# Masking the score pass of a causal attention by spare contraction rows and GpSimd selects instead of mask matmuls

## The edit

Both stacks grow from 98 to 128 partitions. The 30 spare rows hold constants, repeated in each block of 128 columns: row r of the key stack is -1e30 in the columns from 5(r - 97) on, row r of the query stack is 1 in the five columns from 5(r - 98) on and 0 elsewhere. So one matmul of 128 rows masks a diagonal block, but for the triangles inside the 5x5 blocks of the diagonal. What is right of the diagonal block is a second matmul of the old 98 rows. After the exponentials GpSimd sets the upper triangle of the diagonal blocks in `prob` to 0 by `affine_select`, 4 selects of 128x512 in a group, and each `pv` piece waits for its own select (`zeroed`). The constants are made once by GpSimd in two tiles of 128x128, and VectorE copies them into the stacks in four copies and then fills the rows of ones, after the evacuation of the weights. The maxima now go through three banks, the scores through two.

```diff
--- before.py
+++ after.py
@@ -36,6 +36,7 @@
 
 STACK = 6 * HD
 ROWS = STACK + 2
+SUB = 5
 
 
 MAX_UNITS = [(0, 0, 4), (1, 0, 2), (1, 2, 2)] + [(i, h, 1) for i in (2, 3) for h in range(GH)]
@@ -45,9 +46,21 @@
 for _h in (0, 2):
     SC_UNITS += [(_h, 1, (0,)), (_h, 1, (1, 3)), (_h + 1, 1, (0,)), (_h + 1, 1, (1, 3)), (_h, 2, (2,))]
 NSC = len(SC_UNITS)
-SC_BANK = [0, 1, 2, 0, 1, 2, 0, 1, 2, 1]
-
-SC_BEFORE = [6 - NSC, 9 - NSC, 8 - NSC, 0, 1, 2, 3, 4, 5, 7]
+MASK_ORDER = [0, 1, 3, 2]
+MASKED_AFTER = {7: (0,), 8: (1, 3), 9: (2,)}
+SC_BANK = [k % 2 for k in range(NSC)]
+
+SC_BEFORE = [k - 2 for k in range(NSC)]
+
+
+def max_at(gr, k):
+
+    return (gr * NMAX + k) % 3
+
+
+def max_ahead(gr, k):
+
+    return 1 if gr == 0 and k < 2 else 2
 
 PWIDTH = [T - P * j for j in range(NT)]
 POFF = [0, 512, 1024, 896]
@@ -144,7 +157,7 @@
             return ctx.enter_context(nc.sbuf_tensor(name, shape, dt))
 
         bank = [stack.enter_context(nc.psum_tensor(f"bank{i}", [P, 512], F32)) for i in range(8)]
-        max_bank, sc_bank, pv_bank, job_bank = bank[0:2], bank[2:5], bank[5], bank[6:8]
+        max_bank, sc_bank, pv_bank, job_bank = bank[0:3], bank[3:5], bank[5], bank[6:8]
 
 
         q_dram = nc.dram_tensor("q_parts", [BATCH, 3, GROUPS, HD * GH, T], BF16, kind="Internal").ap()
@@ -172,7 +185,6 @@
     mask_qk = sb(ctx, "mask_qk", [P, P], BF16)
     causal = sb(ctx, "causal", [P, T], F32)
     masked = sb(ctx, "masked", [P, 2, T], F32)
-    mask_kq = sb(ctx, "mask_kq", [P, P], BF16)
 
     wT = {n: sb(ctx, f"{n}T", [P, 2, NH2, D], BF16) for n in ("wq", "wk", "wv", "wo")}
     gwT = sb(ctx, "gwT", [P, NH2, 32], F32)
@@ -188,8 +200,9 @@
     cT = sb(ctx, "cT", [P, 2, NH2, T], BF16)
     parts = {"q": sb(ctx, "q_sb", [P, 3, NH2, T], BF16), "k": sb(ctx, "k_sb", [P, 3, NH2, T], BF16)}
     rest = sb(ctx, "rest", [P, 2, T], F32)
-    qs = sb(ctx, "qs", [ROWS, GROUPS, GH, T], BF16)
-    ks = sb(ctx, "ks", [ROWS, GROUPS, GH, T], BF16)
+    qs = sb(ctx, "qs", [P, GROUPS, GH, T], BF16)
+    ks = sb(ctx, "ks", [P, GROUPS, GH, T], BF16)
+    tail_of = {n: sb(ctx, f"{n}_tail", [P, P], BF16) for n in ("q", "k")}
     prob = sb(ctx, "prob", [P, 2, GH, PALL], F32)
     v_new = sb(ctx, "v_new", [P, NT, D], F32)
     v_aug = sb(ctx, "v_aug", [P, NT, HEADS, 32], F32)
@@ -219,10 +232,12 @@
     gates = sb(ctx, "gates", [P, 2], F32)
     bo_rep = sb(ctx, "bo_rep", [P, D], F32)
     w_loaded = {n: sem(f"{n}_loaded") for n in ("wq", "wk", "wv", "wo", "gate_w")}
-    gates_loaded, consts, cast, turned, hi_taken, evac, tanh_done, bias_done = (
-        sem(n) for n in ("gates_loaded", "consts", "cast", "turned", "hi_taken", "evac", "tanh_done", "bias_done"))
+    gates_loaded, consts, cast, turned, hi_taken, evac, tanh_done, bias_done, tails, tails_made = (
+        sem(n) for n in ("gates_loaded", "consts", "cast", "turned", "hi_taken", "evac", "tanh_done", "bias_done", "tails",
+                         "tails_made"))
     order = [(n, o) for n in ("wq", "wk", "wv", "wo") for o in range(NH2)]
-    CONSTS = 11
+    CONSTS = 9
+    TAILS = 5
 
     def turned_weights(name, o, i, r, src_bank):
         dst, src = wT[name][:, r, i, o * P:(o + 1) * P], src_bank[:, i * P:(i + 1) * P]
@@ -244,7 +259,7 @@
     hi_done = {n: sem(f"{n}_hi_done") for n in ("q", "k", "mt", "tx", "tc", "yb")}
     rest_split = sem("rest_split")
     max_filled, max_read = sem("max_filled"), sem("max_read")
-    sc_filled, exp_done = sem("sc_filled"), sem("exp_done")
+    sc_filled, exp_done, zeroed = sem("sc_filled"), sem("exp_done"), sem("zeroed")
     pv_filled, pv_read = sem("pv_filled"), sem("pv_read")
     rden_done, vaug_done, res_done = sem("rden_done"), sem("vaug_done"), sem("res_done")
     ln_stats = {n: sem(f"{n}_stats_done") for n in ("ln1", "ln2")}
@@ -381,7 +396,7 @@
             last.then_inc(turned, 1)
 
             pe.wait_ge(evac, n + 1)
-            pe.wait_ge(cast, 2)
+            pe.wait_ge(cast, 1)
 
             def piece(body, p):
                 kind, b = p[0], p[1]
@@ -396,9 +411,9 @@
                     if k == 0:
                         wait(pe, stack_loaded[gr], count(b, 192, 192))
 
-                    wait(pe, max_read, n - 1)
+                    wait(pe, max_read, n - max_ahead(gr, k))
                     w = P * (i + 1)
-                    dst = max_bank[(gr * NMAX + k) % 2]
+                    dst = max_bank[max_at(gr, k)]
                     for h in range(nh):
                         last = nc.tensor.matmul(
                             dst[:, h * w:(h + 1) * w], qs[0:STACK, gr, h0 + h, i * P:(i + 1) * P],
@@ -412,23 +427,27 @@
                     h0, nh, tiles = SC_UNITS[k]
                     if k == 0:
                         wait(pe, mrow_loaded[gr], count(b, 32, 32))
+                        if isinstance(b, int) and b == 0 and gr == 0:
+                            pe.wait_ge(tails, TAILS)
 
                     wait(pe, exp_done, count(b, GROUPS * NSC, gr * NSC + SC_BEFORE[k] + 1))
                     at = 0
                     for h in range(nh):
                         for j in tiles:
                             dst = sc_bank[SC_BANK[k]]
-                            nc.tensor.matmul(dst[:, at:at + PWIDTH[j]], ks[:, gr, h0 + h, j * P:(j + 1) * P],
-                                             qs[:, gr, h0 + h, j * P:T], start=True, stop=False)
-                            last = nc.tensor.matmul(dst[:, at:at + P], identb[:, :], mask_kq[:, :],
-                                                    start=False, stop=True)
+                            last = nc.tensor.matmul(dst[:, at:at + P], ks[:, gr, h0 + h, j * P:(j + 1) * P],
+                                                    qs[:, gr, h0 + h, j * P:(j + 1) * P], start=True, stop=True)
+                            if PWIDTH[j] > P:
+                                last = nc.tensor.matmul(
+                                    dst[:, at + P:at + PWIDTH[j]], ks[0:ROWS, gr, h0 + h, j * P:(j + 1) * P],
+                                    qs[0:ROWS, gr, h0 + h, (j + 1) * P:T], start=True, stop=True)
                             at += PWIDTH[j]
                     last.then_inc(sc_filled, 1)
                 elif kind == "pv":
                     gr, j = p[2], p[3]
                     n = count(b, GROUPS, gr)
+                    wait(pe, zeroed, n * NT + MASK_ORDER.index(j) + 1)
                     if j == 0:
-                        wait(pe, exp_done, (n + 1) * NSC)
                         wait(pe, vaug_done, count(b, 1, 1))
 
                         wait(pe, pv_read, n)
@@ -620,11 +639,11 @@
                         wait(dve, max_read, n - 1)
                         wait_apart(dve, max_filled, n + 1, passed["dve"])
                         nc.vector.tensor_tensor_reduce(
-                            masked[:, k % 2, 0:w], max_bank[(gr * NMAX + k) % 2][:, 0:w], causal[:, T - w:T], 1.0, LOWEST,
+                            masked[:, k % 2, 0:w], max_bank[max_at(gr, k)][:, 0:w], causal[:, T - w:T], 1.0, LOWEST,
                             ALU.add, ALU.max, mx[:, gr % 2, h0, i:i + 1]).then_inc(max_read, 1)
                         return
                     wait(dve, max_filled, n + 1)
-                    nc.vector.tensor_reduce(mx[:, gr % 2, h0:h0 + nh, i], max_bank[(gr * NMAX + k) % 2][
+                    nc.vector.tensor_reduce(mx[:, gr % 2, h0:h0 + nh, i], max_bank[max_at(gr, k)][
                         :, 0:nh * w].rearrange("p (h w) -> p h w", h=nh), AX.X, ALU.max).then_inc(max_read, 1)
                 elif kind == "mt+":
 
@@ -714,7 +733,6 @@
 
 
 
-            nc.vector.memset(ks[STACK:ROWS, :, :, :], 1.0).then_inc(cast, 1)
             dve.wait_ge(consts, CONSTS)
             nc.vector.tensor_copy(identb[:, :], ident[:, :]).then_inc(cast, 1)
             piece(-1, ("ln1", 0, 0))
@@ -728,6 +746,14 @@
                     last = nc.vector.tensor_tensor(dst, src, hi, ALU.subtract)
                 last.then_inc(evac, 1)
 
+            dve.wait_ge(tails_made, 5)
+            for n, to in (("q", qs), ("k", ks)):
+                for gr in range(0, GROUPS, 2):
+                    dst = to[STACK:P, gr:gr + 2, :, :].rearrange("p g h (j c) -> p (g h j) c", c=P)
+                    nc.vector.tensor_copy(dst, tail_of[n][STACK:P, :].unsqueeze(1).broadcast_to(
+                        [P - STACK, 2 * GH * NT, P])).then_inc(tails, 1)
+            dve.wait_ge(tails, TAILS - 1)
+            nc.vector.memset(ks[STACK:ROWS, :, :, :], 1.0).then_inc(tails, 1)
             dve.wait_ge(gates_loaded, 48)
             dve.wait_ge(tanh_done, 1)
             nc.vector.tensor_scalar(bias[:, :], bo_rep[:, :], tanh_g[:, 0:1], None, ALU.mult).then_inc(bias_done, 1)
@@ -755,6 +781,13 @@
                     nc.gpsimd.tensor_tensor(out=res_t[:, :, :], in0=res_t[:, :, :],
                                             in1=bias[:, :].unsqueeze(1).broadcast_to([P, NT, D]),
                                             op=ALU.add).then_inc(res_done, 1)
```

(25 more changed lines are left out.)

## The computation

```python
def attention(x, context, Wq, Wk, Wv, Wo, bo):
    q, k, v = x @ Wq.T, context @ Wk.T, context @ Wv.T          # in 16 heads of 16
    scores = jnp.einsum('bhqd,bhkd->bhqk', q, k) * SCALE
    causal = jnp.tril(jnp.ones((t, kv_t), dtype=bool))
    scores = jnp.where(causal[None, None, :, :], scores, -jnp.inf)
    probs = jax.nn.softmax(scores, axis=-1)
    y = jnp.einsum('bhqk,bhkd->bhqd', probs, v)
    return y @ Wo.T + bo
...
x = x + jnp.tanh(g_xattn[0]) * attention(layernorm(x), ctx_1024, Wq, Wk, Wv, Wo, bo)
x = x + jnp.tanh(g_ffn[0]) * experts(layernorm(x), gate_w, w_gate, w_up, w_down)
```

## Where the time went without the edit

| what | value |
|---|---|
| time, median of 3 runs | 2071.72 us (2069.85 to 2073.26) |
| the profiled execution: its own time, its span | 2071.41 us, 2069.4 us |
| busy over the span: TensorE, VectorE, ScalarE, GpSimd | 1888.7, 1178.8, 931.6, 582.8 us |
| L423, mask matmuls of the score pass, x1024 | busy 193.0 us, mean 220 ns of one |
| L421, score matmuls, x1024 | busy 268.8 us, mean 302 ns |
| L403, matmuls of the maximum pass, x1024 | busy 282.1 us, idle before them 65.7 us |
| L622, masked maximum on VectorE, x512 | busy 304.1 us, mean 616 ns |
| L534, exponentials on ScalarE, x640 | busy 372.1 us, mean 596 ns |
| L1111, a subtraction of VectorE of 128x512, x256 | mean 692 ns |

### Its profile

One profiled execution on the slowest core, in us unless ns is written; L12 is line 12 of the kernel. 1 busy time (PEld: TensorE's weight loads), 2 busy tenths in 40 slices (PEclk: granted clock), 3 DMA queues, 4 the chain that ended last, 5 costly groups with the idle time before them and its releaser, 6 DMA issues.

```text
span 2069.4 us, 42083 instructions
## 1 busy us (share of the span) xinstructions
PE 1888.7 (91%) x14056; PEld 1121.2 (54%) x14056; DVE 1178.8 (57%) x2825; ACT 931.6 (45%) x1780; POOL 582.8 (28%) x492
## 2 busy tenths in 40 slices
PE   3899999999999999998189999999999999999997
PEld 1455555555555555554036656556555565565665
DVE  4777788787788887875743343443434434334332
ACT  2355555555555555555143343343433434434332
POOL 2122222222222222221323233233232332423322
PEclk9799999999999999999589999999999999999999
DMA  3534444444444443342755466454663546534412
GB/s 112 114 114 115 118 116 124 138 141 129 138 119 132 130 133 111 118 127 72 200 110 100 82 113 120 82 95 87 125 109 77 94 88 125 107 62 81 73 26 26
DMA packets 311030, 221.51 MB, mean 107 GB/s; under 512 B 193016, under 2 KB 292480, under 8 KB 310912
## 3 DMA queue, kind: packets, MB, share of 16 engines
q1 hardware_dynamic: 286336, 186.35, 36.1%
q0 software_dynamic: 24576, 33.57, 10.2%
HBM read 118.63 MB, written 58.72 MB: 86 GB/s over the span
## 4 chain that ended last, share of the span: by engine, by line
PE 46%; DVE 2%; DMA 2%; issue 1%; POOL 0%; ACT 0%; DVEq 0%; POOLq 0%
PE bank L1001 10%; PE bank L1002 10%; PE bank L1003 10%; PE bank L1019 5%; PE bank L1017 5%; PE bank L1018 5%; DMA out<-y,row_now 1%; DVE top_at L1070 1%; DVE work L1073 1%; DVE top L1068 1%; POOL out L961 0%; DVE h L1108 0%; ACT y L1055 0%; DMA rows<-tokens,row_now 0%; POOL rows L953 0%
## 5 line engine op out<-in xcount | busy, mean ns | idle before, releaser
L534 ACT ACTIVATE prob<-bank 128x512 f32<-128x512 f32 x640 | 372.1, 596 | 237.4 <-PE bank L423 229.8
L961 POOL DMA_INDIRECT out<-y,row_now x128 | 201.6, 1575 | 658.1 <-ACT y L1055 633.7
L1108 DVE TENSOR_TENSOR h<-bank,silu 128x512 f32<-128x512 f32 x256 | 176.2, 688 | 339.9 <-PE bank L1003 317.5
L403 PE MATMUL bank<-ks,qs 96*128 96x128 bf16 (+3 forms) x1024 | 282.1, 308 | 65.7 <-DVE mx L622 40.4
L622 DVE CUSTOM_DVE_ANT_0 masked<-bank,causal 128x384 f32<-128x384 f32 (+1 forms) x512 | 304.1, 616 | 45.4 <-PE bank L403 43.9
L1047 ACT ACTIVATE h<-h 128x512 bf16<-128x512 f32 x256 | 161.2, 630 | 347.6 <-DVE h L1108 327.3
L1111 DVE TENSOR_TENSOR h<-h 128x512 bf16<-128x512 f32 x256 | 177.2, 692 | 179.4 <-ACT h L1047 175.7
L1019 PE MATMUL bank<-downT,h 128*128 128x256 bf16 x1024 | 279.1, 273 | 0.0
L1018 PE MATMUL bank<-downT,h 128*128 128x256 bf16 x1024 | 279.1, 273 | 0.0
L1017 PE MATMUL bank<-downT,h 128*128 128x256 bf16 x1024 | 279.1, 273 | 0.0
L421 PE MATMUL bank<-qs,ks 98*128 98x512 bf16 (+3 forms) x1024 | 268.8, 302 | 0.1
(11 more groups left out here) (146 smaller groups left out, 2821.6 us busy)
## 6 DMA issues: line engine op xcount, KB each, us to landing
qs<-q_parts SPq DMA_DIRECT2D x384, 64.0 KB, 2.6
ks<-k_parts SPq DMA_DIRECT2D x384, 64.0 KB, 2.8
q_parts<-q_sb SPq DMA_DIRECT2D x32, 384.0 KB, 3.1
k_parts<-k_sb SPq DMA_DIRECT2D x32, 384.0 KB, 3.2
x_t<-in_x SPq DMA_DIRECT2D x16, 512.0 KB, 4.1
ctx_t<-in_ctx SPq DMA_DIRECT2D x16, 512.0 KB, 4.9
res_t<-in_x SPq DMA_DIRECT2D x16, 512.0 KB, 5.6
out<-x SPq DMA_DIRECT2D x16, 512.0 KB, 3.2
```

The costliest lines, as they stand in the source:

```text
L403: last = nc.tensor.matmul(dst[:, h * w:(h + 1) * w], qs[0:STACK, gr, h0 + h, i * P:(i + 1) * P], ks[0:STACK, gr, h0 + h, 0:w], start=True, ...
L534: nc.scalar.activation(prob[:, gr % 2, h0:h0 + nh, POFF[tiles[0]]:POFF[tiles[0]] + w], sc_bank[SC_BANK[k]][:, 0:nh * w].rearrange("p (h w) ...
L961: nc.gpsimd.indirect_dma_start(out_rows, bass.IndirectOffsetOnAxis(ap=row_now[:, par, CHUNK * c + s:CHUNK * c + s + 1], axis=0), y[:, c % ...
```

## On the chip

The kernel now needs 1.6% less time.

The changed kernel takes 2038.04 us, median of 4 runs (2035.69 to 2045.17), against 2071.3 us before: ratio 0.9839, 95% interval 0.9824 to 0.9854, 1.6% faster. The profiled execution of the changed kernel took 2035.69 us, its span is 2033.7 us. A later set of runs of the same kernel gave 2040.25 us, ratio 0.9841 (0.9818 to 0.9863).

The account below looks back on a forecast made before the run. TensorE was taken to set the pace in the attention stage, its largest wait being for VectorE's row maxima. Removed work and third maximum bank together -51 us, start +17, sum -34: 2038 us, range 2012 to 2068.

Parts of the forecast that it names:

- removed mask matmuls: Attention stage, TensorE: of 56 us removed work some 39 us remain, as it already waits for VectorE in three steps of ten.
- third maximum bank: Attention stage: lets VectorE fall one unit further behind, worth perhaps 12 of the 79 us TensorE waits for row maxima.
- the start: Before the first normalization: fill of ones (6.88 us) and four copies up to 3.4 us each, +10 to +21, +17 summed.
- The removed work: Attention stage: 1024 mask matmuls gone, about 59 us, less perhaps 3 us for 768 more instructions: TensorE loses 56 us.
- The score bank given up: Attention stage: the third score bank is hardly missed, as ScalarE is half idle; no size given.
- The selects: Attention stage, GpSimd: 256 selects at about 0.60 us, 154 us, each well ahead of its product; no contention expected.
- The way to the other side: Attention stage: VectorE paces, two score banks add waits for exponentials; 15 us won against 21 of start, 2078 us; slower 0.12.

## Afterwards

### Why the time came out as predicted, though two steps of the sum were wrong

The prediction was 2038 us, from 39 us for removed mask matmuls, 12 us for a third maximum bank and 17 us lost at the start. The time is 2038.04 us. But the total is right by luck: two wrong terms cancel.

**The main cause is the third maximum bank.** With the banks changed alone (three for maxima and two for scores in place of two and three), mask matmuls kept, the kernel took 2049.45 us against 2073.96, 24.5 us less. With the masks changed alone, old banks, it took 2071.52 us, 2.4 us less. With the masks changed and two banks each for maxima and scores it took 2070.91 us, where the full change on the same chip takes 2040.25: in the changed kernel the third maximum bank is worth 31 us. In the attention loop itself the two parts weigh about the same. From the first token cast of GpSimd, one of which ends each sequence, to the last, 794.8 us before, the banks alone win 15.5 us, the masks alone 13.9, and both together 39.7. But the masks have to pay 14 us of setup out of theirs: alone they win 2.4 us of the whole time, and on top of the bank about 8 (ratio 0.9878 with the banks alone, 0.9839 with both).

**The removed work was sized rightly.** The prediction said 56 us of TensorE time. Between the first normalization and the end of attention TensorE's busy time fell from 878.8 to 820.1 us, by 58.7.

**What of it remains was not: 39 us predicted, 17 measured with the old banks and 29 with the new ones** (972.2 to 955.1 us and 950.8 to 921.8 us, from the first normalization to the end of attention). The prediction took the share of steps in which TensorE waits for VectorE in the kernel before, three of ten, and kept seven tenths of the gain. The share itself was misread: from 100 to 1000 us its weight loads waited 112 times for masked and 21 times for unmasked maxima, in some 660 maximum units, which is two of ten. With two of ten the term would have been 45 us and further off, so it is the method that failed. With less work between two maximum units TensorE runs into the filled banks more often and for longer. From 300 to 800 us the wait of the weight loads for masked maxima rose from 50.5 to 63.1 us when the masks went alone, and from 69 to 80 times; that for unmasked ones rose from 5.6 to 24.2 us. A share of waits read from the old trace is not the share after it. For one sequence some 3.2 us of work went and 1.35 us of time.

**The third maximum bank: 12 us predicted, 25 to 33 measured.** The prediction took 12 of the 79 us that the weight loads waited for masked maxima, and gave no reason for that share. In the kernel before, the bank brought 24.5 us, after the masks had gone 31 us of whole time; between the first normalization and the end of attention that is 955.1 to 921.8 us, 33 us. VectorE is not the bottleneck on average (727 of 922 us busy). It goes through one list of pieces in order, and falls behind where one of them waits for ScalarE or GpSimd, as at 428 us of the kernel before, 1.23 us of waiting and 0.69 us of work. Two banks did not reach over this gap and TensorE stood 0.98 us; at the same place of the changed kernel three banks did. They do not reach over all of them: over the whole attention stage the weight loads wait 104 us for maxima in the kernel before, 155 with the masks alone, 62 with the banks alone and still 81 in the changed kernel. The two parts of the change help each other: in the loop their gain together is 10 us more than the sum of each alone.

**The score bank given up is not missed where it could be tested.** Predicted as hardly missed. With the masks gone and two maximum banks, two score banks (2070.91 us, ratio 0.9988) and three (2071.52 us, ratio 0.9988) are the same. Beside three maximum banks it was not tested; there the score weight loads wait 14.6 us for the exponentials, 4.0 before.

**The start: 17 us predicted, 14.05 measured** at the first normalization, ahead of which VectorE now makes four copies of the constants into the stacks and fills the two rows of ones. The copies took 1.18 us each and not up to 3.4: a bf16 copy moves 3.5 columns a nanosecond here, and the fill's rate, 1.19 by its row, is not that of a copy. The fill cost more than its row says: VectorE idles 1.76 us just before it with no wait shown, so that it holds the chain for 8.65 us and not 6.88. The Trainium skill, page "VectorE: DVE Perf Modes", section "The perf-mode tier table", lists copies of bf16 within SBUF at four times the plain rate, 693 ns for 2048 elements. The measured copy, 1.18 us for 4096 columns, agrees with that. How much of the 14.05 us is left at the end of attention is open: with the copies moved to GpSimd the transposes began 8.0 us earlier, and attention ended only 1.7 to 4.4 us earlier.

**The selects cost nothing measurable, but not for the reason given.** GpSimd's selects set the small triangles on the diagonal to 0. Predicted: 154 us of them with no cost and no contention; they measure 165 us. Without the selects the kernel took 2036.37 us, ratio 0.9821 against 0.9839 with them, intervals that overlap. Yet there is contention. The prediction had looked at a subtraction out of PSUM beside a GpSimd operation. Scalings from SBUF to SBUF do suffer: the second normalization took up to 769 ns with the selects and at most 416 without. No cost of it reached TensorE, which waited 22.0 us in 4 waits for normalizations in both runs.

**The way to the other side** was that two score banks and a busy VectorE leave only 15 us against 21 us of start, 2078 us. Two score banks cost nothing beside two maximum banks. But with two maximum banks VectorE did leave only 17 us, against 14.6 of start. The rival was half right, about a kernel without the third bank.

### What to carry to other kernels

Where TensorE waits for an engine that is not full on average, look at how deep the buffer between them is before removing work: here one more bank alone won 24.5 us, and 1024 matmuls removed without it won 17 us in the loop and 2.4 after the cost of the setup. A bank moved from a consumer that keeps up (ScalarE's scores) to one whose queue stalls now and then (VectorE's maxima) won 24.5 us net. A sum that comes out right says little of its terms; change one part alone before believing it.

### What the hardware showed unexpectedly

While GpSimd copied 32x4096 bf16 (3.63 us each), VectorE's scaling of 128x256 f32 took 3.39 us instead of 0.35, and four normalizations together 4.70 instead of 1.38: it stood until the copy was over. The subtractions of VectorE that read a PSUM bank were not held up: four of 128x128 took 1.30 us in total beside the first of these copies, and 1.29 in the kernel in which GpSimd did not copy. The Trainium skill, page "SBUF — State Buffer", section "Who interferes with whom", says that VectorE and GpSimd share one pair of SBUF ports, which a copy or scaling of VectorE within SBUF in its fast modes and a GpSimd operation take for a whole instruction, the other being blocked. The traces agree: blocked for most of a copy, and free of it with an operand in PSUM. So the gain of handing setup work from VectorE to GpSimd was given back in part: 8.0 us of 14 were won at the start.

The row of the fill of 2x8192 reads 6.88 us both at the start of the kernel before and in the chain of the changed one. In the chain 8.65 us pass from the end of the copy ahead of it to its end. A row's length alone can understate what an instruction costs its engine; the idle time just before it belongs to the reading.
